# A two-layer graph network: sums carried between pairs of tiles in the second layer, and edge data laid out by the host

## The edit

Layer 1 sums pairs of tiles (`PAIR` = 2, 98 windows `w`) and not groups of 8. Each tile is compared with its own pair (from itself onward) and with the next pair; a row whose destination occurs again in the next pair is not sent but carried there: the products of the next window take the kept rows of the window before and the "carry" matrices as further terms. So neighbouring windows never send to the same node, and POOL waits before window w only for window w - 2. DVE does `compare(k)` for 4 tiles in every turn.

Further: all padding groups go (196 tiles, 49 groups; the last group of layer 0 has one tile); the degrees are all gathered before layer 1; the host also passes the indices tile by tile (`src_tiles`, `dst_tiles`) and the edge attributes with a feature in each partition (`features_of`), so that two index loads replace six, PE's transposes and ACT's copies of edge tiles go, and edge features are loaded for 4 groups at a time in rows of 2 KB; the keys of groups 12 and 13 of layer 0 are issued by ACT and not by SP; SP signals landed blocks also between the last stores of the third pass.

```diff
                     def edge_features(g):
-                        sp.dma_start(ea[u][:, 0:n, :], edge_attr[GE * g:GE * g + n * P, :].rearrange(
-                            "(j p) d -> p j d", p=P)).then_inc(g_ea[u], 16)
+                        c = g // CH
+                        if g % CH == 0:
+                            wait(sp, g_ef, CH * (c - 1))
+                            n = min(CH, NL - g) * P
+                            sp.dma_start(eaT[c % 2][:, 0:n], features_of[:, g * P:g * P + n]).then_inc(g_ea[c % 2], 16)
...
-                    def turn(k):
-                        act.wait_ge(g_tp, k + 1)
-                        act.activation(eaT[k % EP][:, :], eaT_p[k % EP], ACT.Copy).then_inc(g_tc, 1)
...
-                        nc.tensor.transpose(eaT_p[g % EP], flat(ea[u]), ident[:, :]).then_inc(g_tp, 1)
...
+                act.wait_ge(g_msg, NL)
+                act.wait_ge(n_h, 2 * NBIG)
+                act.wait_ge(s_pay, PLACED)
+                for g in (PLACED, PLACED + 1):
+                    act.dma_start(keyT[g % 2][:, :], dst[G1 * P * g:G1 * P * (g + 1)].rearrange(
+                        "(a e) -> a e", a=1).broadcast_to((P, G1 * P))).then_inc(s_kin[g % 2], 16)
+                for k in (NBIG - 2, NBIG - 1):
+                    act.wait_ge(n_out[k % RN], 16 * (k // RN + 1))
+                    act.sem_inc(n_landed, 1)
...
                 for k in range(stored, NB):
                     store(k)
+                    while seen_landed < k - 3:
+                        landed(seen_landed)
+                        seen_landed += 1
...
-                for g in range(NM):
-                    pool.wait_ge(t_pay, g + 1)
-                    pool.wait_ge(t_dest, g + 1)
-                    if g:
-                        if EACH * g <= LATE_TILES:
-                            wait(pool, d_late, 16 * EACH * (g - 1))
-                            gather_degrees(pool, FIRST_LATE + EACH * (g - 1), FIRST_LATE + EACH * g)
-                        pool.wait_ge(t_sent[(g - 1) % 2], 16 * G2 * ((g - 1) // 2 + 1))
+                for w in range(NW):
+                    pool.wait_ge(t_pay, w + 1)
+                    pool.wait_ge(t_dest, w // 2 + 1)
+                    wait(pool, t_sent[w % 2], 16 * PAIR * (w // 2))
...
+                def compare(k):
+                    for j in range(J):
+                        n, first = PAIR - j % PAIR, BLOCKS * (j // PAIR) + PAIR * (j % PAIR)
+                        dve.scalar_tensor_tensor(out=block(k, first, n), in0=key[:, j * P:(j + n) * P], scalar=src_k[:, k, j:j + 1], in1=onward[:, 0:n * P],
+                                                 op0=ALU.is_equal, op1=ALU.mult, accum_out=seen[:, k * J + j:k * J + j + 1]).then_inc(t_same_, 1)
...
+                    for j in range(J if k < NL - 1 else PAIR):
+                        at = PAIR * (j // PAIR + 1)
+                        dve.scalar_tensor_tensor(out=block(k, BLOCKS * (j // PAIR) + 3 + PAIR * (j % PAIR), PAIR), in0=key[:, at * P:(at + PAIR) * P],
+                                                 scalar=hop[:, k * J + j:k * J + j + 1], in1=onward[:, P:(PAIR + 1) * P],
+                                                 op0=ALU.is_equal, op1=ALU.mult, accum_out=seen[:, k * J + j:k * J + j + 1]).then_inc(t_met, 1)
...
+                def keep(w):
+                    act.wait_ge(t_tot, w + 1)
+                    act.activation(edge_rows[:, PAIR * w:PAIR * (w + 1), 0:D], tot_p[w % 2].rearrange("p (t d) -> p t d", d=D), ACT.Copy).then_inc(t_pay, 1)
...
+                def sums(w):
+                    pe.wait_ge(t_same_, J * (k + 1))
+                    pe.wait_ge(m_msg, k + 1)
+                    wait(pe, t_met, PAIR * w)
+                    wait(pe, t_pay, w)
...
+                    for n in range(PAIR):
+                        part = tot[:, n * D:(n + 1) * D]
+                        for o in range(n + 1):
+                            m = nc.tensor.matmul(part, block(k, first + n + o), own[o], start=(o == 0), stop=(w == 0 and o == n))
+                        if w:
+                            for o in range(PAIR):
+                                m = nc.tensor.matmul(part, block(before, carry + PAIR * o + n), sent[o], start=False, stop=(o == PAIR - 1))
+                    m.then_inc(t_tot, 1)
```

More of the change, by code:

```diff
@@ L63, in preln_gin_then_gcn @@
     EACH = 2
-    LATE_TILES = 40
     LAG = 4
@@ L189, in scatter @@
             pool.sem_inc(pool_go, 1)
-            for j in range(G1):
+            for j in members(g):
                 t = g * G1 + j
@@ L563, in vector_program @@
                     start_places(dve)
-                    for k in range(NG):
-                        if k + 2 < NG:
+                    for k in range(NL):
+                        if k + 2 < NL:
                             stats(k + 2)
-                        chains(k + 2 if k + 2 < NG else None, k + 1 if k + 1 < NG else None)
+                        chains(k + 2 if k + 2 < NL else None, k + 1 if k + 1 < NL else None)
                         messages(k)
@@ L1348, in scalar_program @@
                     act.activation(hT[k % RH], hT_p[k % R], ACT.Copy).then_inc(m_hT, 1)
[L1349 removed]
+                    if k >= 2:
+                        keep(2 * k - 3)
+                    if k + 1 < NL:
                         relu(k + 1)
[L1351 removed]
+                    if k + 2 < NL:
                         root(k + 2)
[L1353 to L1355 removed]
+                    if k:
+                        keep(2 * k - 2)
+                for w in range(NW - 3, NW):
+                    keep(w)
             def tensor_program(pe):
@@ L1405, in tensor_program @@
                     m.then_inc(m_w, 1)
-                    if k + 1 < NG:
+                    if k:
+                        sums(2 * k - 2)
+                    if k + 1 < NL:
                         turn(k + 1)
-                    if k >= MS and k % MS == 0:
-                        sums(k // MS - 1)
-                sums(NM - 1)
+                    if k:
+                        sums(2 * k - 1)
+                for w in range(NW - 2, NW):
+                    sums(w)
             return sync_program, gpsimd_program, vector_program, scalar_program, tensor_program
@@ L1467 @@
     from concourse.bass_utils import run_bass_kernel_spmd as _run
+    inputs = {name: _np.asarray(a) for name, a in inputs.items()}
+    tiles = 8 * -(-inputs["src"].shape[0] // 1024)
+    padded = [(0, tiles * 128 - inputs["src"].shape[0])]
+    for end in ("src", "dst"):
+        inputs[end + "_tiles"] = _np.pad(inputs[end], padded).reshape(tiles, 128).T
+    ea = _np.pad(inputs["edge_attr_32"], padded + [(0, 0)])
+    inputs["features_of"] = ea.reshape(tiles // 4, 4, 128, -1).transpose(1, 3, 0, 2).reshape(4 * ea.shape[1], -1)
     nc = _bacc.Bacc("TRN2", target_bir_lowering=False, num_devices=1)
```

294 lines of the change are left out of this document (131 added, 163 removed).

## What the kernel has to compute

```python
# layer 0 (GIN)
h  = relu(layernorm(x))
m  = h[src] + relu(edge_attr @ We + be)            # one message per edge
h  = (1 + eps) * h + segment_sum(m, dst)
h  = relu(batchnorm(h @ W1 + b1)); h = relu(batchnorm(h @ W2 + b2))
x  = x + h
# layer 1 (GCN); here row = src, col = dst
h  = relu(layernorm(x))
m  = deg(src)^-.5 * deg(dst)^-.5 * h[dst]
x  = x + segment_sum(m, src) @ Wl.T + bl
```

## Where the time went without the edit

| | |
|---|---|
| median of 3 runs | 2003.53 us (2001.22 to 2012.31) |
| the profiled execution | 2003.57 us, span of its trace 2001.8 us |
| busy, share of span | PE 72%, DVE 64%, POOL 63%, ACT 60% |
| mean granted TensorE clock | 0.869 of full speed |
| stages (us from the span's start) | prologue 0 to 16, layer norm and messages to 424, rest of layer 0's sums to 650, first pass to 930, second to 1110, third to 1498, layer 1 to the end |

### One profiled run, no edit

The page is one execution under the profiler, slowest core; times in us unless marked ns, Lnnn a source line. Parts: engine busy times, 40 slices in busy tenths (PEclk is TensorE's granted clock), DMA queues, the critical chain, the costliest instruction groups (busy, mean ns, idle before and its releaser), DMA issues. The chain is left out here.

```text
span 2001.8 us, 25920 instructions
## 1 busy us (share of the span) xinstructions
PE 1449.5 (72%) x7006; PEld 922.4 (46%) x7006; DVE 1274.4 (64%) x4175; ACT 1193.0 (60%) x1994; POOL 1257.7 (63%) x1024
## 2 busy tenths in 40 slices
PE   3655555529979999997999787777767889885020
PEld 1123233316659555553444344444436888885020
DVE  5989998936677444445777654454459999993000
ACT  3989898959962767675777565555554444441000
POOL 6676774526666666567771026566625888888876
PEclk9986666659999999998999898999987999997565
DMA  7999999943346999999665699999983444443333
GB/s 227 329 325 330 334 317 303 304 121 54 61 65 148 315 330 330 329 339 258 208 208 190 246 414 388 406 405 404 405 342 78 66 65 73 69 67 30 30 31 30
DMA packets 219804, 449.25 MB, mean 224 GB/s; under 512 B 70364, under 2 KB 122726, under 8 KB 213434
## 3 DMA queue, kind: packets, MB, share of 16 engines
q1 hardware_dynamic: 141156, 394.20, 54.3%
q0 software_dynamic: 76800, 53.41, 19.0%
q10 hardware_dynamic: 1728, 0.27, 0.1%
HBM read 279.81 MB, written 167.96 MB: 224 GB/s over the span
## 5 line engine op out<-in xcount | busy, mean ns | idle before, releaser
L192 POOL DMA_INDIRECT out_dram<-big,places x200 | 323.3, 1617 | 230.7 <-DMA out_dram<-big,places 128.5
L1194 POOL DMA_INDIRECT out_dram<-big,places x200 | 330.0, 1650 | 88.4 <-issue 71.1
L1178 POOL DMA_INDIRECT big<-out_dram,dst_i x200 | 203.6, 1018 | 255.5 <-SPq L1142 154.8
L1363 PE MATMUL psum<-work,w 128*128 128x512 f32 x392 | 205.7, 650 | 87.6 <-ACT work L1310 87.5
L480 POOL DMA_INDIRECT big<-in_x_dram,src_i x200 | 196.4, 982 | 85.5 <-issue 63.7
L592 ACT ACTIVATE big<-n_x,n_nm,n_rs 128x128 f32<-128x128 f32 x592 | 231.6, 482 | 27.5 <-issue 27.5
L705 POOL DMA_INDIRECT norm<-inv_sqrt_degree,src_i x200 | 198.2, 991 | 70.6 <-issue 62.8
L635 PE MATMUL psum<-WeB,g_eaT 128*128 128x512 f32 x100 | 92.3, 1022 | 153.8 <-ACT g_eaT L599 153.8
L1203 DVE TENSOR_SCALAR work<-work,cols 128x1024 f32<-128x1024 f32 x98 | 74.7, 762 | 185.4 <-ACT work L1318 185.4
L973 PE MATMUL psum<-work,w 128*128 128x512 f32 x392 | 184.4, 593 | 0.2 <-ACT work L1009 0.2
L1057 PE MATMUL psum<-work,w 128*128 128x512 f32 x392 | 171.4, 600 | 14.0 <-ACT work L1047 14.0
(11 more groups left out here) (182 smaller groups left out, 3141.0 us busy)
## 6 DMA issues: line engine op xcount, KB each, us to landing
work<-y_feature_major SPq DMA_DIRECT2D x132, 512.0 KB, 6.1
rows<-out_dram SPq DMA_DIRECT2D x98, 512.0 KB, 5.9
rows<-in_x_dram SPq DMA_DIRECT2D x98, 512.0 KB, 12.0
out_dram<-big SPq DMA_DIRECT2D x48, 1024.0 KB, 8.3
out_dram<-big SPq DMA_DIRECT2D x73, 528.0 KB, 14.1
n_x<-in_x_dram SPq DMA_DIRECT2D x74, 512.0 KB, 5.9
y_feature_major<-work SPq DMA_DIRECT2D x66, 512.0 KB, 4.9
out_dram<-rows SPq DMA_DIRECT2D x24, 528.0 KB, 8.3
```

The source lines that it names most:

```text
L192: pool.indirect_dma_start(out=table[:, :], out_offset=bass.IndirectOffsetOnAxis(ap=dest[:, t:t + 1], axis=0), in_=flat(msgs)[:, t * D:(t + ...
L1178: pool.indirect_dma_start(out=edge_rows[:, g * J + j, :], out_offset=None, in_=out[:, :], in_offset=bass.IndirectOffsetOnAxis(ap=dst_i[:, ...
L1194: pool.indirect_dma_start(out=out[:, :], out_offset=bass.IndirectOffsetOnAxis(ap=dest[:, g * G2 + j:g * G2 + j + 1], axis=0), in_=edge_row ...
L1363: m = nc.tensor.matmul(psum[u % 2][:, h * BANK:(h + 1) * BANK], w2[:, :], feats[u % 2][:, h * BANK:(h + 1) * BANK], start=True, stop=True)
```

## Timing with the edit

Change in run time: -5.5%.

The changed kernel takes 1892.02 us (median of 4 runs, 1890.69 to 1905.79); the kernel before, on the same chip, 2005.43. The ratio is 0.9447, with a 95% interval of 0.9395 to 0.9499. The forecast was 1883, the range 1845 to 1935. The profiled execution took 1891.96, its span is 1890.2, 111.6 us less than before.

What follows compares the result with a forecast made beforehand. POOL's serial sends with landing waits bound the end; earlier stages had several engines near their limits. Layer 1's -90 and -30 before it, from 2003.57, gave 1883 us, range about 1845 to 1935.

Steps and rivals of the forecast that it cites:

- the pitch beside DVE: Layer 1: POOL needs 4.02 us per window of two sends while DVE works, from 1.70 us a send plus 0.31.
- Rival 2: Layer 1: PE becomes the bound, its clock at 1.2 GHz; 1966 us throughout, 1925 halfway; chance 0.08.
- rival 4: Layer 1: landing takes longer with two windows in flight, so each window pays 2.32 us; 2106 us; chance 0.02.
- Rival 3: Layer 1: POOL stands still during DVE instructions with two SBUF inputs, 3.9 of 7.0 us; 2039 us; chance 0.03.
- Before layer 1: All stages up to the first pass: its start comes 30 us earlier, and the later passes move along.
- Prologue, -2: Prologue: two index loads in place of six end earlier, saving 2 us.
- start, -3.8: Start of layer norm: the square root no longer waits behind ACT's copy of the second edge tile, saving 3.8 us.
- The 49 turns, -9: Layer norm turns: half of the 17 us from DVE's idle time for ACT and DMA comes back, saving 9 us.
- Rival 1: Layer norm and keys give nothing, since DMA stays the limit; 1904 us; chance 0.16.
- Keys, -12.4: Layer 0 keys of groups 12 and 13: on ACT's queue they land in 6.2 us, not 18.6, saving 12.4.
- Last group, -3: Before the first pass: layer 0's last group has 1 tile for 5, so PE's 3.36 us nearly go, saving 3.
- The slack of 31 at the end of the first pass: First pass end, gated by POOL's sends: slack 9 plus 22 from earlier and fewer sends allows the 30 us shift.

Runs made afterwards that it cites:

- experiments 7 and 8: Changed kernel plus 896 extra DVE columns in each turn of layer 1, as one instruction (1914.29 us) or as four of 224 (1928.97 us).
- Experiment 3: Changed kernel with each layer norm block's store cut in two by columns, ACT waiting for each half by itself: 1873.96 us.
- experiment 2: Changed kernel with the old edge loads, PE transposes and ACT copies put back: 1891.49 us.
- Experiment 4: Changed kernel with the landed signals for the last two stores given by SP and not by ACT ahead of its counting steps: 1886.51 us.
- experiment 5: Changed kernel with the layer norm's last store, 106 partitions, sent as two of 10 and 96 partitions: 1873.46 us.

## Afterwards

### Why the prediction was right, and where it was not

**Layer 1: right in mechanism, one term off in size.** The first send was to move to 1514 less the shift of the earlier stages: 1514 - 8.2 = 1506, and it is at 1506.05; the third window, for 1526 less the shift, starts at 1516.98. DVE's turn (7.0) is 7.05, POOL stays the bound, the two windows in flight cost no wait. The step that was mis-sized is the pitch beside DVE, 4.02 us for a window, which carried 1.70 us a send over from the earlier trace rows; it is 3.88, with sends of 1.60. For the 82 windows before 1823.83 that is 12 of the 13 us that layer 1 gave beyond the forecast. The traces show why the row didn't carry over. A send loses the rest of the DVE instruction that it meets (experiments 7 and 8). In the earlier trace rows 50 of 101 sends took over 1.59 us and lost 0.30 us each, up to 0.80, beside compares of up to 1.29 us; in the changed kernel it is 38 of 141, which lost 0.17 each and at most 0.24, beside instructions of at most 0.68. I should have cut that term along with the compares. The low end of the range is off too: its bounds add up to 1850, not 1845.

**Rival 2** (PE's clock) and **rival 4** (longer landing) did not come: clock 1.00 in the stretch, 3.3 us of waits on landing. **Rival 3** (POOL shut out) didn't either. The Trainium skill (SBUF — State Buffer, Who interferes with whom) has the shared ports locked for one whole instruction, and the other side blocked. The trace agrees, one instruction at a time: the slowed sends end 1.43 to 1.45 us after the DVE instruction that they meet. What was wrong is the price that I worked out, POOL standing still for all of DVE's work with two inputs: a send waits at one point only, 1.55 - 1.43 = 0.12 us after its start, and most sends meet nothing there.

**Before layer 1: -30 came as -8.2.** Step by step:

- *Prologue, -2, and start, -3.8.* The square root came at 23.57 and not 29.02, 5.5 earlier, both terms nearly in full. But DVE then waited 3.2 us for the second group's gather, and the first apply starts only 2.1 earlier (33.3 for 35.4).
- *The 49 turns, -9: this step failed.* It took DVE's waits for ACT and DMA as time that lighter loads would give back. They were the shadow of a loop that the change doesn't touch: apply, store, landing, apply two turns on. Experiment 3 cuts it and gets 25 us and more; experiment 2 shows that the edge rows alone are worth nothing here. The stage ended 0.8 us later than before in this profile, and 2 to 5 earlier in those of kernels with the same layer norm (419.3 to 422.3 for 424.4), where 15 were forecast with the two terms above. A stage still 408 us long was one of the signs of being wrong that I had named. Rival 1 was right on this stage, though not for its reason: the DMA engines were not the limit.
- *Keys, -12.4: the keys did, what they release did not.* DVE's compare came 6.7 us after the stage's end where it had been 19.6. The sentence that failed is that nothing of ACT's stands behind the keys "but the landed signals, which wait for later events". Behind these signals stand ACT's own counting steps: they began only 3.9 us sooner after the stage's end. Experiment 4 takes the wait away and they begin 9 us sooner still.
- *Last group, -3.* From ACT's first step to the first pass it took 199.2 us before and 193.6 after, 5.6 less. With +0.8 and -3.9 that makes the -8.7.
- *The slack of 31 at the end of the first pass* was never used up by the change, but it was too wide: with the first pass starting 9 to 12 us earlier than in the changed kernel, POOL's sends already hold it (experiments 2 and 4). I moved the sends with the layer norm, and they don't start with it: they start when the last store has landed.

So 1883 was within 9 us by luck: 13 us too little in layer 1 stood against 22 too much before it.

### What to carry to other kernels

A wait that profits from cover is worth its full price once for each item: make the items small only if the next one can already be in flight. Before pricing an earlier event, walk down the program of the engine that it releases and of the one that issues it: the first wait there that does not move gives the gain back. Idle time that a profile can't name, just ahead of writes into a ring of buffers, is to be checked against the landing of the transfer that last read the buffer.

### What the hardware showed that I had not expected

A store's time depends on how its partitions divide. The last store of the layer norm, 106 partitions and 848 KB, took 20 us to land, half of it with nearly nothing beside it. The stretch 434 to 444 of the changed kernel in 40 slices (DMA share in tenths, then GB/s):

```profile
DMA  1110111479873412220011101011100111010111
GB/s 43 76 53 33 66 66 66 125 258 397 281 188 94 147 53 76 86 96 33 33 66 66 66 33 66 33 66 66 66 33 33 66 66 66 33 66 33 66 66 66
```

Apart from one load of keys the share is mostly 0 or 1 tenth, at 33 or 66 GB/s. As 10 and 96 partitions it no longer held anything 8 us after its issue (experiment 5); as two stores of 106 partitions it held ACT as long as before (experiment 3), so it is the partitions that count and not the number of stores. The Trainium skill (DMA: Bandwidth & Descriptors, Why a DMA increments its semaphore by 16 and not by 1) says that a transfer is dealt over the largest number of engines up to 16 that divides the slowest dimension of both its sides; here that is the partitions, which gives 2 for 106 and 16 for 96. The trace agrees: two of 16 engines would be a share of 0.125. The 18.6 us of the key load in the earlier trace rows were most likely this store: DVE and POOL there were released within 0.1 us of each other, and in the changed kernel a key load that SP issued behind the store, at 434.82, took 11.2 us, to just after the store's landing, while the two on ACT's queue took 6.6 and 9.8.

And a stage's end moved by 6 us between profiles of kernels that are the same up to there (419.3 to 425.2), while three of four runs of the changed kernel agreed within 2 us: no stage's end should be read from one profile to less than that.
